# Cross-attention and FFN megakernel: VectorE's order in the FFN's first two passes, and one block for both paths

### What does this kernel compute?

```python
x = x + _L0_xattn_ref(ctx_512, _layernorm(x, axis=-1), W0, ..., W1, ...)   # two GAT layers, 8 heads x 128
x = x + _L0_ffn_ref(_layernorm(x, axis=-1), Wr, br, W1, b1, W2, b2)

def _L0_ffn_ref(x, Wr, br, W1, b1, W2, b2):
    logits = (x @ Wr + br)[..., 0]
    weights, idx = jax.lax.top_k(logits, k)            # k = 128 of 1024 rows
    fx = ...                                           # the chosen rows
    h = jax.nn.gelu(fx @ W1 + b1, approximate=False)   # W1 [1024, 4096]
    out_l = h @ W2 + b2                                # W2 [4096, 1024]
    ...
    return x.at[bidx, tokens].add(softmax(weights) * out_l)
```

### What was edited?

In pass 0, VectorE makes the low parts of pass 1's first two weight chunks ahead of sums 3 and 4 instead of ahead of sum 0. VectorE takes six tiles of the fourth graph behind pass 0's sums and two in pass 1 (four and four before), and both norms in pass 1's up part (one at the end of pass 0 and one behind pass 1's first sum before). ScalarE makes the base of tiles 0 to 3 behind pass 1, and of 4 to 7 in pass 2's up part. Lead path and full path stand in one block; each engine reads the flag when a semaphore says it is written, and the semaphores are cleared only if the full path runs.

```diff
@@ VectorE's turn of a pass
-            if not (isinstance(p, int) and p == PASSES - 1):
+            if not first and not (isinstance(p, int) and p == PASSES - 1):
                 for j in range(2):
                     w1_low(e, (p + 1) * FG + j, j, False)
             for r, (b, h) in enumerate(blocks_of(p)):
+                if first and r in (3, 4):
+                    w1_low(e, FG + r - 3, r - 3, False)
                 e.wait_ge(down_made, downs(p) + r + 1)
@@ VectorE, beside
-                if p == 0 and FG <= at < FG + 4:
+                if p == 0 and FG <= at < FG + 6:
                     s.dve_tile(e, B - 1, at - FG)
-                if p == 0 and at == FG + 4:
-                    s.dve_norm(e, B - 1, 0)
-                if p == 1 and at < FG:
-                    s.dve_tile(e, B - 1, NT // 2 + at)
-                if p == 1 and at == FG:
-                    s.dve_norm(e, B - 1, 1)
+                if p == 1 and at < 2:
+                    s.dve_tile(e, B - 1, at + 6)
+                if p == 1 and 2 <= at < FG:
+                    s.dve_norm(e, B - 1, at - 2)
@@ ScalarE, beside
-                if p == 1 and at < FG:
-                    s.act_base(e, B - 1, at)
                 if p == 1 and at == FG:
-                    for t in range(NT // 2, NT):
+                    for t in range(NT // 2):
                         s.act_base(e, B - 1, t)
+                if p == 2 and at < FG:
+                    s.act_base(e, B - 1, NT // 2 + at)
@@ the verdict and the blocks
-            e.tensor_scalar(flag[:], e1, -1.0, 1.0, ALU.mult, ALU.add).then_inc(bound_made, 1)
+            e.tensor_scalar(flag[:], e1, -1.0, 1.0, ALU.mult, ALU.add).then_inc(verdict, 1)
...
-        layers_block.close()
-
-
-        block = ctx.enter_context(nc.Block())
-
-        @block.gpsimd
-        def _(e):
-            numbers = sorted(x.num for x in sems)
...
         def whenever_flagged(e, program):
+
+            e.wait_ge(lead.verdict, 1)
             v_flag = e.value_load(flag[0:1, 0:1])
             with e.If(v_flag > 0):
+                e.wait_ge(go, 1)
                 program(e)
             e.end_ifs()
...
+        block = ctx.enter_context(nc.Block())
+
+        @block.sync
+        def _(e):
+            lead.sync(e)
+            rest.sync(e)
+
+        @block.gpsimd
+        def _(e):
+            lead.gpsimd(e)
+            rest.gpsimd(e)
+            lead.over(e)
```

More of the change, by code:

```diff
@@ L512, in pool, with over @@
                                  in_=rows[:, b], in_offset=None).then_inc(scattered, 16)
+    f.pool = pool
+    def over(e):
         e.wait_ge(scattered, B * 16)
-    f.pool = pool
+    f.over = over
     def dve_tokens(e, b):
@@ L899, in build_lead @@
             sem("argmax_" + x) for x in ("made", "turned", "ready", "out"))
+        verdict = kept.enter_context(nc.semaphore("verdict"))
         index_in, bound_made, bound_spread = sem("index_in", True), sem("bound_made"), sem("bound_spread_made")
@@ L1275, in chunks_of, with sync @@
             return (g, ((0, 1, 2), (3, 4, 5), (6, 7), ())[S % GS]) if g < B * NQ else (g, ())
-        layers_block = ctx.enter_context(ExitStack())
-        block = layers_block.enter_context(nc.Block())
-        @block.sync
-        def _(e):
+        lead = Names()
+        def sync(e):
             def w1_chunk(c):
@@ L1365, in _, with gpsimd @@
             f.sp(e, beside)
-        @block.gpsimd
-        def _(e):
+        def gpsimd(e):
             def x1(b):
@@ L1396, in _, with vector @@
             f.pool(e)
-        @block.vector
-        def _(e):
+        def vector(e):
             v.inc(e.memset(bounds[:], 0.0))
@@ L1560, in _, with scalar @@
             f.dve(e, beside)
-        @block.scalar
-        def _(e):
+        def scalar(e):
             for t in range(2):
@@ L1635, in _, with tensor @@
             f.act(e, beside)
-        @block.tensor
-        def _(e):
+        def tensor(e):
             k.pe(e)
@@ L1698, in _, with build_full @@
             f.pe(e, beside)
-        layers_block.close()
-        block = ctx.enter_context(nc.Block())
-        @block.gpsimd
-        def _(e):
-            numbers = sorted(x.num for x in sems)
[L1708 to L1716, removed]
+        lead.sync, lead.gpsimd, lead.vector, lead.scalar, lead.tensor = sync, gpsimd, vector, scalar, tensor
+        lead.numbers, lead.verdict, lead.over = sorted(x.num for x in sems), verdict, f.over
+        return lead
+def build_full(nc, a, out, flag, gone, go, lead):
     mask_dram = nc.dram_tensor("mask", (B * N, N), F32, kind="Internal").ap()
@@ L1796, in whenever_flagged, with whenever_flagged_first, sync @@
         def whenever_flagged(e, program):
+            e.wait_ge(lead.verdict, 1)
             v_flag = e.value_load(flag[0:1, 0:1])
             with e.If(v_flag > 0):
+                e.wait_ge(go, 1)
                 program(e)
             e.end_ifs()
-        block = ctx.enter_context(nc.Block())
-        @block.sync
-        def _(e):
+        def whenever_flagged_first(e, program):
+            e.wait_ge(lead.verdict, 1)
+            v_flag = e.value_load(flag[0:1, 0:1])
+            with e.If(v_flag > 0):
+                lead.over(e)
+                numbers = list(lead.numbers)
+                while numbers:
+                    n = 1
+                    while n < len(numbers) and numbers[n] == numbers[0] + n:
+                        n += 1
+                    e.sem_clear(range(numbers[0], numbers[0] + n))
+                    numbers = numbers[n:]
+                e.memset(gone[:], 0.0).then_inc(go, 1)
+                program(e)
+            e.end_ifs()
+        rest = Names()
+        def sync(e):
             def program(e):
@@ L1856, in program, with vector @@
                 f.pool(e)
-            whenever_flagged(e, program)
-        @block.vector
-        def _(e):
+                f.over(e)
+            whenever_flagged_first(e, program)
+        def vector(e):
             def mask_tile(n):
@@ L2049, in _ @@
             whenever_flagged(e, program)
+        rest.sync, rest.gpsimd, rest.vector, rest.scalar, rest.tensor = sync, gpsimd, vector, scalar, tensor
+        return rest
 def build(nc, a, out):
@@ L2058, in build, with _ @@
         flag = ctx.enter_context(nc.sbuf_tensor("flag", [P, 1], I32))
-        build_lead(nc, ctx, a, out, rows_dram, argmax_dram, place_dram, flag)
-        build_full(nc, a, out, flag)
+        gone = ctx.enter_context(nc.sbuf_tensor("gone", [P, 1], F32))
+        go = ctx.enter_context(nc.semaphore("go"))
+        lead = build_lead(nc, ctx, a, out, rows_dram, argmax_dram, place_dram, flag)
+        rest = build_full(nc, a, out, flag, gone, go, lead)
+        block = ctx.enter_context(nc.Block())
[7 more added lines that the diff above has]
+            rest.gpsimd(e)
+            lead.over(e)
+        @block.vector
+        def _(e):
+            lead.vector(e)
+            rest.vector(e)
+        @block.scalar
+        def _(e):
+            lead.scalar(e)
+            rest.scalar(e)
+        @block.tensor
+        def _(e):
+            lead.tensor(e)
+            rest.tensor(e)
 def kernel(**inputs):
```

### What does the profiler show before the change?

The page is one execution under the profiler, slowest core; times in us unless marked ns, Lnnn a source line. Parts: engine busy times, 40 slices in busy tenths (PEclk is TensorE's granted clock), DMA queues, the critical chain, the costliest instruction groups (busy, mean ns, idle before and its releaser), DMA issues.

```text
span 838.6 us, 9574 instructions
## 1 busy us (share of the span) xinstructions
PE 671.0 (80%) x3280; PEld 557.0 (66%) x3280; DVE 548.5 (65%) x1091; ACT 336.5 (40%) x566; POOL 161.0 (19%) x139
## 2 busy tenths in 40 slices
PE   0005878968997699969477999998989999999991
PEld 0004667746876578847476878786868888888991
DVE  9877797979876887788238968354453435254771
ACT  4535454544653264335241725170412414050750
POOL 0326131464606600711320000200000000001000
PEclk9999898979899799989697999999999999999996
DMA  8933067476279637999994665640421414142830
GB/s 253 315 134 113 10 232 287 163 158 157 100 262 272 156 126 269 249 239 373 358 237 132 185 220 178 206 140 26 124 78 51 151 50 150 35 143 101 253 122 29
DMA packets 94087, 143.37 MB, mean 171 GB/s; under 512 B 7634, under 2 KB 67154, under 8 KB 94036
## 3 DMA queue, kind: packets, MB, share of 16 engines
q1 hardware_dynamic: 84308, 115.44, 41.6%
q0 software_dynamic: 9728, 27.30, 14.2%
HBM read 115.42 MB, written 27.30 MB: 170 GB/s over the span
## 4 chain that ended last, share of the span: by engine, by line
PE 52%; DVE 22%; DMA 11%; issue 5%; ACT 4%; POOL 3%; SPq 0%; ACTq 0%; DVEq 0%; POOLq 0%
PE ps L741 20%; PE ps L723 19%; PE ps L994 8%; PE ps L945 3%; DMA fw<-in_L_ffn_W_dram 3%; DVE bn L245 3%; DVE ps L247 2%; DMA layer_rows<-y 2%; DVE diag L321 2%; POOL x L233 1%; DVE top_at L1033 1%; DVE top L1032 1%; DVE hT_lo L975 1%; DMA fx<-layer_rows,token 1%; DMA cx<-in_ctx_dram,ctx_list 1%
## 5 line engine op out<-in xcount | busy, mean ns | idle before, releaser
L741 PE MATMUL ps<-fxT_hi,fw_hi 128*128 128x512 f32 (+2 forms) x352 | 121.9, 346 | 2.5 <-DVE fxT_lo L567 2.5
L741 PE MATMUL ps<-fxT_hi,fw_lo 128*128 128x512 f32 (+2 forms) x352 | 121.6, 345 | 0.0
L741 PE MATMUL ps<-fxT_lo,fw_hi 128*128 128x512 f32 (+2 forms) x352 | 121.5, 345 | 0.0
L723 PE MATMUL ps<-fw_hi,hid_hi 128*128 128x512 f32 x256 | 106.3, 415 | 16.2 <-DVE fx L646 9.1
L994 PE MATMUL ps<-w_hi,hT_hi 128*128 128x512 f32 x256 | 106.7, 417 | 0.0
L723 PE MATMUL ps<-fw_hi,hid_lo 128*128 128x512 f32 x256 | 104.3, 407 | 0.0
L723 PE MATMUL ps<-fw_lo,hid_hi 128*128 128x512 f32 x256 | 104.2, 407 | 0.0
L994 PE MATMUL ps<-w_lo,hT_hi 128*128 128x512 f32 x256 | 103.0, 402 | 0.0
L994 PE MATMUL ps<-w_hi,hT_lo 128*128 128x512 f32 x256 | 102.8, 402 | 0.0
L687 ACT ACTIVATE fw_hi<-fw 128x1024 fp32r<-128x1024 f32 x44 | 46.1, 1049 | 133.6 <-PE ps L723 133.6
L576 DVE TENSOR_TENSOR fw_lo<-fw,fw_hi 128x1024 fp32r<-128x1024 f32 x44 | 52.9, 1222 | 59.0 <-ACT fw_hi L667 58.9
(11 more groups left out here) (225 smaller groups left out, 1301.7 us busy)
## 6 DMA issues: line engine op xcount, KB each, us to landing
fw<-in_L_ffn_W_dram SPq DMA_DIRECT2D x88, 512.0 KB, 4.7
xa<-in_x_dram SPq DMA_DIRECT2D x32, 512.0 KB, 5.3
x<-in_x_dram SPq DMA_DIRECT2D x8, 2048.0 KB, 11.1
out_dram<-x SPq DMA_DIRECT2D x32, 512.0 KB, 5.7
layer_rows<-y SPq DMA_DIRECT2D x16, 512.0 KB, 4.8
x<-in_L_xattn_W_dram SPq DMA_DIRECT2D x8, 512.0 KB, 7.4
cs<-in_ctx_dram SPq DMA_DIRECT2D x16, 256.0 KB, 3.2
y<-in_L_xattn_W_dram SPq DMA_DIRECT2D x2, 512.0 KB, 8.4
```

Of the source, the lines that this page charges most:

```text
L723: ins = e.matmul(ps[:, 2 + r % 2], hids[w][:, j, b * P:(b + 1) * P], w2s[x][:, j, h * HALF:(h + 1) * HALF], start=(j == 0 and n == 0), sto ...
L741: ins = e.matmul(ps[:, j % 2, at], w1s[w][:, j % 2, kk], fxT[x][:, kk, at], start=(kk == 0 and i == 0), stop=(kk == KD - 1 and i == 2))
```

### How long did it take before?

| | before |
|---|---|
| median of 3 runs | 839.01 us |
| the profiled execution | 840.29 us, span 838.6 us |
| TensorE busy | 671.0 us (80%) |
| VectorE busy | 548.5 us (65%) |
| ScalarE busy | 336.5 us (40%) |
| shares of the chain that ended last | PE 52%, DVE 22%, DMA 11%, issue 5% |
| low part of one weight chunk (VectorE) | 1.22 us |
| one tile of the fourth graph (VectorE) | two statistics 1.28 us, the product 1.22 us, from start to start about 3.0 us with a sum |
| one norm of four tiles (VectorE) | 456.8 to 460.9 us |
| the sum of one down block (VectorE) | 0.69 us |
| one weight load, from issue to landing | 4.7 us (median of 88) |

### What happened to the run time?

Run time went down by 0.62%.

The changed kernel takes 833.35 us (median of 8 runs, 827.65 to 836.28), the kernel before 838.55 us in the same sessions: a ratio of 0.9938 with a 95% interval of 0.9914 to 0.9963, or 5.2 us less. The profiled execution of the changed kernel took 827.65 us and is the shortest of its eight, so its end must not be set against that of the profile before. Stretches inside one execution are a better measure, and the table gives them. The table's zero is pass 0's first up matmul.

What follows compares the result with a forecast made beforehand. TensorE was taken to bound most of the FFN, with VectorE releasing it in the first passes. 839 less 2.5 us (left of the first passes' gain) and 8 us (the end) made 828.5 us, range 823.5 to 834.

Steps and rivals of the forecast that it cites:

- Pass 0: Pass 0's third to sixth down blocks can start near 436, not 444.96; the pass ends near 449, not 458.6: 10 us won.
- Pass 1 gives some back: Pass 1's up part gets 22.5 us of VectorE's work for 16.7 us of TensorE's; about 6 us are left at its end.
- Pass 2: Pass 3's weight loads, issued behind late stores near 512, bring the low parts near 518, not 520.8; two or three us remain.
- The rival that forecast 842 us: Slower case: pass 3's weights land 8 us later, the fourth graph's gathers slip, the branch's code loads hide nothing: 842 us.
- The end: After the last scatter, one block lets other engines do barriers, semaphore clearing, flag load and branch earlier: 8 us won.

### Why was the prediction right, and which of its steps were off?

The forecast was 828.5 us with a range of 823.5 to 834; the time is 833.35 us. The direction and the range hold, the likeliest value was 5 us too low: 10.5 us were forecast and 5.2 came. The change is 0.6%, which lies in the class "within 1%" that had a chance of 0.25, and not in "faster by over 1%" with 0.72. That the time stayed inside the range is in part luck: a term that was in no sum, the place of the tensors (below), worked for the change.

**The main cause** of the 5.2 us is the end of the kernel. With one block for both paths and the old order in the FFN, the kernel took 831.03 us against 838.96. The time from the start of the last scatter to the end of the span was 8.5 us there, where three kernels with the paths in blocks of their own had 14.2 to 15.2 us, so the end is worth 5.7 to 6.7 of its 7.9 us; the rest goes with the place of the tensors (below). The new order of the first two passes, put in alone, made the kernel slower: 842.67 us against 838.96, a ratio of 1.0037 (1.0021 to 1.0053). The two medians' differences, -7.9 and +3.7 us, add up to -4.2 us; the change measured -5.2.

**Pass 0: right.** The step was that the sums of pass 0's down blocks no longer stand behind low parts that wait for a weight load, worth 10 us. Pass 0's down blocks were done 36.7 us after its first up matmul instead of 47.2, and TensorE's wait of 9.1 us at the first sum was replaced by one of 1.0 us.

**Pass 1 gives some back: about right.** Two tiles, both norms and the low parts in the up part were counted as 22.5 us of VectorE's work for 16.7 us of TensorE's, and 6 us of the gain were said to be left. The two figures by themselves take 5.8 us off the 10 and leave 4.2. Measured were 4.9 us (82.4 against 87.3 us after the first up matmul). TensorE's waits stand where VectorE is late: 2.4 us for the low part of the hidden rows, which is new, and 3.2 us at the first sum, where it had been 2.8.

**Pass 2: the term that was mis-sized.** The step was that pass 3's loads, issued behind stores that wait for ScalarE, land a few us later, so that two or three us of the gain remain. The mechanism is the one that the runs show, but nothing remained: pass 2's first sum started 112.2 us after pass 0's first up matmul, where it had started at 111.6. The first load was issued about where the forecast had it (101.7 us after the first up matmul; 512 us in the old kernel's time would be 100.6). What was sized too small is the way from there to the low parts. They were put at 518 in the old kernel's time, 106.6 us after the first up matmul, and as the old kernel made both in 2.35 us the sum could have followed at 109. They were made at 108.2 and, after a gap, at 111.1 us. The loads came in a bunch: the second W1 load was issued 2.4 us behind the first and took 5.8 us to land, and the median of pass 3's loads was 6.5 us against 4.0 before. TensorE waited 6.4 us for the sum, where it had waited 0.9, and from 94.6 to 119.6 us after the first up matmul the granted clock was 0.86, against 0.93 over the same stretch before.

That the order of SyncE's issues is the cause, and not VectorE's own work, is shown by moving nothing but the four late stores behind pass 3's loads: 825.13 us against 838.96, with the stretch from the first up matmul to the last scatter at 406.1 instead of 411.9 us. With the stores there, the new order of the passes is worth the 5.9 us between 831.03 and 825.13. The rival that forecast 842 us, with the loads 8 us late and nothing gained at the end, comes close in number to the 842.67 us of the order alone; that is luck, as its low parts were made 2 to 4 us later than the 106.6 and 107.8 us forecast, and not 8.

**The end: a little too high.** One block was counted as 8 us, because the other engines do barriers, clearing, flag and branch earlier; 5.7 to 6.7 us were measured. Which of these paid is open. With GpSimd's wait for the scatters put ahead of its flag and branch, the stretch grew by only 0.9 us (one execution), so GpSimd's own overlap is not the main part.

**Not seen at all: where the tensors lie.** The change allocates one more word per partition ahead of nearly everything else, and all later SBUF tensors move by 32 bytes. In five kernels with them moved, the first up matmul of pass 0 came at 405.4 to 408.9 us and the first transfers ran at 286 to 296 GB/s; in three with them in the old place, at 411.4 to 412.7 us and 268 to 271 GB/s. The old kernel with this word alone took 837.20 us, ratio 0.9970 (0.9951 to 0.9989). The changed kernel with the tensors kept in the old place took 835.54 us against 838.97, ratio 0.9942, which its times can't tell from the changed kernel's 0.9938. The profiles put the first up matmul 2.5 to 7.3 us earlier, the medians put the effect at 1 to 4 us in the old kernel. It has to be in the sum, or the cost of the order doesn't fit: 6 to 7 us from the end and some 2 from the place, less 3.7 for the order, make 4 to 5 us, and 5.2 were measured. The changed kernel's own profile hides the last of these, since its stretch from the first up matmul to the last scatter is unchanged (411.9 against 412.0 us). Three more profiles with the same order give 412.8, 414.6 and 415.4 us for it, the last two with the tensors in the old place.

### What carries over to other kernels?

When work is put later on an engine, look at which queue waits for it in program order: a store that waits for the moved work holds up every load behind it. Here that cost what the move had gained, and about 7 us came back when four stores went behind the loads. Before a profile's early stretch is explained, check whether the allocation has shifted; a change of 32 bytes is a variable of its own, and a control that only adds the allocation takes one run. Further blocks behind the main path are paid at the end, where nothing hid them here (14.2 to 15.2 us against 8.5).

### What did the runs show of the hardware that was not expected?

- SBUF tensors moved by 32 bytes changed the rate of the first transfers from 268-271 GB/s to 286-296 GB/s, with the same bytes in the whole run (115.44 MB on the hardware queue, in every kernel). The Trainium skill, page "DMA: Bandwidth & Descriptors", section "How a descriptor splits into AXI transactions", says that the first transaction of a descriptor that does not start on a 256-byte boundary starts at the boundary below, and that the bytes before the start are fetched unused and cost beats. The rates go the way of this rule, as the tensor that takes x's loads starts at byte 212704 of its partition in the slow kernels and at 212736, a multiple of 256, in the fast ones. That this is the cause is not shown: these loads write the tensor and do not fetch from it, and no run moves it alone.
- With lead path, clearing and full path in blocks of their own, the last scatter's start was 14.2 to 15.2 us ahead of the end of the span (three kernels), with one block 8.5 us (four kernels).
- After TensorE's wait of 7.0 us in pass 2 of the kernel with the order alone, the granted clock from the first to the third sum was 0.50, which is its lower level of 1.2 GHz, and the two sums were 6.3 us apart (525.65 to 531.91). Before, after a wait of 0.9 us, it was 0.68 and they were 5.4 us apart (523.05 to 528.43).
- Executions of one kernel spread widely here: 827.65 to 836.28 us for the changed one. A single profile can lie 6 us off the median, and two kernels that are the same up to the last scatter had 405.4 and 408.9 us ahead of the FFN.
